# Second mixer of a two-layer image model: a third slot for the split rows, and its row steps in another order

**Profile.** One profiled execution on the slowest core, in us unless ns is written; L12 is line 12 of the kernel. 1 busy time (PEld: TensorE's weight loads), 2 busy tenths in 40 slices (PEclk: granted clock), 3 DMA queues, 4 the chain that ended last, 5 costly groups with the idle time before them and its releaser, 6 DMA issues.

```text
span 2728.1 us, 66251 instructions
## 1 busy us (share of the span) xinstructions
PE 2003.4 (73%) x26354; PEld 1633.2 (60%) x26354; DVE 1524.1 (56%) x4901; ACT 1167.8 (43%) x2192; POOL 1244.9 (46%) x1252
## 2 busy tenths in 40 slices
PE   3666433169999668898888888889885332499997
PEld 2555423157777557777777777777764232377775
DVE  4887742235666455565656555555555443266665
ACT  2332111056777544444444444444422110377775
POOL 2111255546877623343333333333331555477766
PEclk8777555579999878888888888888875555699999
DMA  6100011356666430000000000000000112566663
GB/s 137 39 20 20 17 52 53 133 169 193 208 205 205 127 71 3 3 3 2 3 3 3 3 3 3 3 3 3 2 3 6 47 52 67 176 205 210 206 201 124
DMA packets 99383, 203.48 MB, mean 75 GB/s; under 512 B 53158, under 2 KB 58911, under 8 KB 99096
## 3 DMA queue, kind: packets, MB, share of 16 engines
q10 hardware_dynamic: 21312, 102.00, 11.2%
q1 hardware_dynamic: 56024, 59.20, 8.1%
q0 software_dynamic: 21760, 38.33, 4.0%
HBM read 148.85 MB, written 52.58 MB: 74 GB/s over the span
## 4 chain that ended last, share of the span: by engine, by line
PE 38%; DVE 9%; ACT 8%; issue 5%; another core or an unknown queue 3%; DMA 1%; POOL 1%; SPq 0%; ACTq 0%; POOLq 0%; DVEq 0%
PE ps L1050 9%; PE ps L940 4%; PE ps L941 4%; PE ps L942 4%; ACT rounded L792 3%; PE ps L1082 3%; PE ps L1096 2%; ACT xn L834 2%; ACT arena L834 2%; PE ps L1053 1%; DVE arena L1171 1%; PE ps L972 1%; PE ps L1093 1%; DVE stats_y L1297 1%
## 5 line engine op out<-in xcount | busy, mean ns | idle before, releaser
L1050 PE MATMUL ps<-rounded 128*128 128x224 f32 (+1 forms) x2256 | 392.1, 321 | 67.6 <-ACT rounded L792 52.8
L1050 PEld LDWEIGHTS ps<-rounded 128*128 128x128 f32 x2256 | 345.6, 224 | 119.1 <-ACT rounded L792 76.8
L940 PE MATMUL ps<-rounded 97*128 97x512 f32 (+2 forms) x952 | 391.0, 411 | 11.2 <-issue 5.1
L941 PE MATMUL ps<-rounded 97*128 97x512 f32 (+2 forms) x952 | 376.7, 396 | 0.0
L942 PE MATMUL ps<-rounded 97*128 97x512 f32 (+2 forms) x952 | 376.1, 395 | 0.0
L572 POOL DMA_INDIRECT rows<-arena x256 | 246.7, 964 | 219.1 <-DVEq L1564 143.5
L770 ACT ACTIVATE rounded<-ps 128x512 fp32r<-128x512 f32 x444 | 267.4, 602 | 171.1 <-PE ps L942 141.8
L1631 DVE TENSOR_TENSOR rounded<-arena,rounded 128x512 fp32r<-128x512 f32 x296 | 221.9, 750 | 202.2 <-ACT arena L771 185.2
L604 POOL TENSOR_TENSOR rounded<-arena,rounded 128x512 fp32r<-128x512 f32 x148 | 192.4, 1300 | 170.9 <-DVE arena L1614 96.9
L771 ACT ACTIVATE arena<-ps 128x512 f32<-128x512 f32 x444 | 266.9, 601 | 0.0
L972 PE MATMUL ps<-gw,arena 97*128 97x4 f32 x512 | 113.2, 346 | 176.3 <-issue 104.9
(11 more groups left out here) (237 smaller groups left out, 4108.1 us busy)
## 6 DMA issues: line engine op xcount, KB each, us to landing
rounded<-weights_by_expert ACTq DMA_DIRECT2D x148, 673.0 KB
arena<-rows SPq DMA_DIRECT2D x74, 392.0 KB
rows<-xn SPq DMA_DIRECT2D x17, 392.0 KB
residual<-in_x SPq DMA_DIRECT2D x16, 384.0 KB, 6.4
residual<-after_ffn SPq DMA_DIRECT2D x16, 384.0 KB, 6.0
weights_by_expert<-rounded SPq DMA_DIRECT2D x8, 672.0 KB, 3.2
rows<-arena POOLq DMA_INDIRECT x256
after_ffn<-arena POOLq DMA_INDIRECT x148
```

What stands on the lines that cost most here:

```text
L940: pe.matmul(dst, left[0], right[0], start=start, stop=False)
L941: pe.matmul(dst, left[1], right[0], start=False, stop=False)
L1050: pe.matmul(dst[:, 0:w], x3[:, x_part, n, slot, tokens], wtap[:, w_part, n, y + 1, 0:w], start=(y == 0 and n == x_part == w_part == 0), st ...
```

**Old kernel.**

- median of three runs: 2728.49 us (2727.02 to 2729.85)
- the profiled execution: 2729.93 us, span 2728.1 us
- mean granted TensorE clock: 0.797
- TensorE matmul busy: 2003.4 us, 73% of the span
- VectorE / GpSimd / ScalarE busy: 1524.1 / 1244.9 / 1167.8 us
- first and last convolution matmul (L1050): 975.2 and 2006.5 us

**Task.**

```python
zxbcdt = xf @ W_in                       # xf: normalized tokens
z, xBC = zxbcdt[..., :192], zxbcdt[..., 192:416]
dt = softplus(zxbcdt[..., 416:] + dt_bias)
xBC = silu(depthwise_conv3x3(xBC) + b_conv)
x_inner, B, C = split(xBC)               # 12 heads of 16; 16 states
# scan in chunks of 16 tokens, per head:
y = (C B^T * exp(segsum(A dt))) (x_inner dt) + C state_in * exp(cumsum)
y = y + x_inner * D
y = layer_norm(y) * gamma + beta
x = x + (y * silu(z)) @ W_out
```

**Change tried.** The split rows get three slots instead of two (the arena shrinks by 1,400 words for it, an early tile of the first mixer and `xd` move to other memory) and are made seven steps ahead instead of three; `szt` gets three slots as well. The calls in the `step` of every engine are put in another order or into other steps: TensorE's `sums` follows the convolution, the two halves of `u_columns` come one step apart, ScalarE's shifted copies are spread over two steps, and VectorE's series for dt and the norms of y and of the tokens are spread over steps.

```diff
-ARENA = 20000
+ARENA = 18600
-SLOTS = 2
+SLOTS = 3
-HEAD, TAIL = 2 * Q, SIDE // 2
+HEAD, TAIL = 3 * Q, SIDE // 2
...
-        T_AHEAD, U_LAG = 3, 11
+        T_AHEAD, U_LAG = 7, 11
...
 # GpSimd step
                 if (c := quad(g, r, 4)) is not None:
+                    pool.wait_ge(s["cv_ev"], Q * c + Q)
+                    scaled(c, xd, d_par.unsqueeze(1).to_broadcast([P, Q, NH]), "xd")
                     steps_from(g, c, 0)
+                if (c := quad(g, r, 5)) is not None:
                     steps_from(g, c, 1)
-                if (c := quad(g, r, 5)) is not None:
                     scaled(c, xdt, dt[:, c % 2, :, :], "xdt")
...
-                if (c := quad(g, r, 9)) is not None:
-                    scale_and_bias(pool, ch, Q, c + 1, y_norm)
-                if (k := quad(g, r, -6)) is not None:
+                if (k := quad(g, r, 2 - T_AHEAD - 4)) is not None:
                     scale_and_bias(pool, ch, Q, LN_MIX1 + k + 1, token_norm)
 # ScalarE step, after
+  conv_tanh(r); decays(r-5); z_tanh 0 (r-4); affine 1 (r-U_LAG-1); spread (r+T_AHEAD);
+  z_tanh 1 (r-5); apply_norm y (r-10); affine 0 (r-U_LAG); exp (r-3);
+  shift_rest piece 0 (r+T_AHEAD-3); pair_decay(r-5); shift_rest pieces 1 to 3;
+  shift_most (r+T_AHEAD-1); apply_norm tokens (r+T_AHEAD+2)
 # TensorE step
                     conv(g, i)
-                if (c := quad(g, r, U_LAG)) is not None:
-                    u_columns(g, c, 0)
+                if (c := quad(g, r, 5)) is not None:
+                    sums(g, c)
                 if (q := quad(g, r, 4)) is not None:
                     z_columns(g, q, 0)
+                if (i := row(g, r, 6)) is not None:
+                    scan(g, i)
                 if (q := quad(g, r, 5)) is not None:
                     z_columns(g, q, 1)
                 if (k := quad(g, r, -T_AHEAD)) is not None:
                     to_columns(g, k)
-                if (i := row(g, r, 6)) is not None:
-                    scan(g, i)
-                if (c := quad(g, r, 5)) is not None:
-                    sums(g, c)
-                if (c := quad(g, r, U_LAG)) is not None:
-                    u_columns(g, c, 1)
                 if (c := quad(g, r, 14)) is not None:
                     project(g, c)
+                if (c := quad(g, r, U_LAG)) is not None:
+                    u_columns(g, c, 0)
+                if (c := quad(g, r, U_LAG + 1)) is not None:
+                    u_columns(g, c, 1)
                 if (i := row(g, r, 5)) is not None:
                     pairs(g, i)
 # VectorE step, after
+  conv_silu(r); time_steps_begin(r-3); time_steps 6 to 8 (r-4); weigh(r-5); gate 0 (r-13); low (r+T_AHEAD-1);
+  gather_state, gather_row, next_state, gather_skip, attend_mask (r-6; the mask r-5),
+      with time_steps 9 to 13 one behind each; attend(r-5); row_sums_y(r-6);
+  z_silu 0 (r-4); gate 1 (r-13); norm_y (r-9); z_silu 1 (r-5); add_output(r-14);
+  norm_x (r+T_AHEAD+3); time_steps 0 to 5 (r-3)
+            def row_sums_y(i):
+                ch.wait()
+                ch_norm.wait()
+                ch_norm.done(dve.bn_stats(stats_y[:, i % Q, :], yy[:, i // Q % 2, i % Q, :]))
```

More of the change, by code:

```diff
@@ L132, in metaformer @@
         xn = sb("xn", [P, SIDE, D])
+        with nc.sbuf_tensor("early", [P, 2 * SPLIT], F32) as early:
+            pass
         rounded = sb("rounded", [P, 2, SPLIT], F32R)
@@ L183, in metaformer @@
         vh = part(SIDE, D)
-        oh = part(SIDE, D)
+        oh = early[:, 2 * (WROW - 2):2 * (WROW - 2) + SIDE * D].rearrange("p (a b) -> p a b", b=D)
         yb = part(2, 2 * SIDE)
@@ L252, in metaformer @@
         xbc = part(2, Q, XB)
-        szt = part(2, 2, BANK)
+        szt = part(3, 2, BANK)
         yy = part(2, Q, INNER)
@@ L274, in metaformer @@
         xw = part(2, Q, NH, HD)
-        xd = part(2, Q, NH, HD)
+        xd = xn_flat[:, 2 * Q * D:2 * Q * D + 2 * Q * INNER].rearrange("p (c q h e) -> p c q h e", c=2, q=Q, e=HD)
         g4 = part(2, BANK)
@@ L667, in step @@
                 if (c := quad(g, r, 4)) is not None:
+                    pool.wait_ge(s["cv_ev"], Q * c + Q)
+                    scaled(c, xd, d_par.unsqueeze(1).to_broadcast([P, Q, NH]), "xd")
                     steps_from(g, c, 0)
+                if (c := quad(g, r, 5)) is not None:
                     steps_from(g, c, 1)
-                if (c := quad(g, r, 5)) is not None:
                     scaled(c, xdt, dt[:, c % 2, :, :], "xdt")
-                    pool.wait_ge(s["w"], g * NQ + (c + 1))
+                    pool.wait_ge(s["w"], c + 1)
                     scaled(c, xw, wdt[:, :, :], "xw")
+                if (c := quad(g, r, 10)) is not None:
+                    scale_and_bias(pool, ch, Q, c + 1, y_norm)
+                if (c := quad(g, r, 6)) is not None:
                     steps_from(g, c, 2)
-                    scaled(c, xd, d_par.unsqueeze(1).to_broadcast([P, Q, NH]), "xd")
-                if (c := quad(g, r, 6)) is not None:
+                if (c := quad(g, r, 7)) is not None:
                     steps_from(g, c, 3)
-                if (c := quad(g, r, 9)) is not None:
-                    scale_and_bias(pool, ch, Q, c + 1, y_norm)
-                if (k := quad(g, r, -6)) is not None:
+                if (k := quad(g, r, 2 - T_AHEAD - 4)) is not None:
                     scale_and_bias(pool, ch, Q, LN_MIX1 + k + 1, token_norm)
@@ L800, in shift_most, with shift_rest @@
                 moved(x3[third[3], :, 0, k % SLOTS, :], x3[third[0], :, 0, k % SLOTS, :], 1)
-            def shift_rest(g, k):
+            def shift_rest(g, k, pieces):
                 here = x3[:, :, 0, k % SLOTS, :]
[L804 to L807, removed]
+                for n in pieces:
+                    if n == 0:
+                        moved(x3[third[3], :, 1, k % SLOTS, :], here[third[1]], 1)
+                    else:
+                        half = (0, 1, 0)[n - 1]
+                        ins = moved(rest[third[n - 1], k % SLOTS, :].unsqueeze(1), here[third[2], half:half + 1], 1)
+                        if n == 3:
+                            ins.then_inc(s["x3"], 1)
             def conv_tanh(g, i):
@@ L839, in step @@
                     conv_tanh(g, i)
[L840 to L846, removed]
                 if (c := quad(g, r, 5)) is not None:
                     decays(g, c)
-                if (c := quad(g, r, U_LAG)) is not None:
-                    affine(g, c, 0)
                 if (q := quad(g, r, 4)) is not None:
                     z_tanh(g, q, 0)
-                if (q := quad(g, r, 5)) is not None:
-                    z_tanh(g, q, 1)
-                if (c := quad(g, r, U_LAG)) is not None:
+                if (c := quad(g, r, U_LAG + 1)) is not None:
                     affine(g, c, 1)
@@ L858, in step @@
                     spread(g, k)
[L859 to L862, removed]
+                if (q := quad(g, r, 5)) is not None:
+                    z_tanh(g, q, 1)
+                if (c := quad(g, r, 10)) is not None:
+                    apply_norm(lambda n: u4[:, n, :], lambda n: yy[:, c % 2, n, :], moments_y, s["rstd_y"], c + 1, s["u"])
+                if (c := quad(g, r, U_LAG)) is not None:
+                    affine(g, c, 0)
                 if (q := quad(g, r, 3)) is not None:
@@ L865, in step @@
                     act.activation(sp[:, 1, :], sp[:, 0, :], ACT.Exp, scale=-1.0).then_inc(s["exp_dt"], 1)
+                if (k := quad(g, r, 3 - T_AHEAD)) is not None:
+                    shift_rest(g, k, (0,))
+                if (i := row(g, r, 5)) is not None:
+                    pair_decay(g, i)
+                if (k := quad(g, r, 3 - T_AHEAD)) is not None:
+                    shift_rest(g, k, (1, 2, 3))
+                if (k := quad(g, r, 1 - T_AHEAD)) is not None:
+                    shift_most(g, k)
+                if (k := quad(g, r, 2 - T_AHEAD - 4)) is not None:
+                    rows_of = xr[:, k // NQ, k % NQ * Q:(k % NQ + 1) * Q, :]
+                    apply_norm(lambda n: xn[:, k % 2 * Q + n, :], lambda n: rows_of[:, n, :], moments, rstd_ready, LN_MIX1 + k + 1, s["ln"])
             steps_of_rows(step)
@@ L1043, in conv @@
                 for y in rows:
-                    slot = (h + y) // Q % SLOTS
+                    slot = (i + y) // Q % SLOTS
                     tokens = slice((h + y) % Q * P, ((h + y) % Q + 1) * P)
@@ L1252, in z_silu @@
                 dve.wait_ge(s["z_th"], g * (2 * NQ) + (2 * q + n + 1))
-                need(dve, s["gate"], g * NQ + (q - 1))
-                dve.scalar_tensor_tensor(szt[0:D, q % 2, n, :], thz[0:D, :], 1.0, bank(3)[0:D, :], ALU.add, ALU.mult).then_inc(s["z_ev"], 1)
+                need(dve, s["gate"], g * NQ + (q - 2))
+                dve.scalar_tensor_tensor(szt[0:D, q % 3, n, :], thz[0:D, :], 1.0, bank(3)[0:D, :], ALU.add, ALU.mult).then_inc(s["z_ev"], 1)
             def gate(c, n):
@@ L1259, in gate @@
                     dve.wait_ge(s["z_ev"], 2 * c + 2)
```

(63 more changed lines are left out.)

**Estimate beforehand.** TensorE was taken to set the second mixer's pace; a quad falls from 34.3 to 28.8 us, 5.5 us times 31 quads is 170 us, less some 5 us of lead-in: 2728 - 165 = 2563 us, range 2505 to 2645.

**Outcome.** The kernel now needs 7.1% less time.

The changed kernel takes 2534.1 us (2531.99 to 2538.47, four runs) against 2729.2 us for the kernel before on the same chip, a ratio of 0.9288, 95% interval [0.9272, 0.9304]: 195 us less, inside the predicted range and below its likeliest time. The profiled execution has a span of 2530.2 us (before: 2728.1).

A forecast was written before the change was run, and what follows sets the result against it.

The forecast's parts named there:

- The 3.11 us should vanish, and with them the half-speed stretch: Before a quad's first convolution row: copies made a quad ahead remove the 3.11 us wait and about 2.4 us of half-speed loss.
- half-speed term: Convolution behind the long hole: about 4.7 us at clock 0.50, rest of quad at 1.00; about 2.4 us a quad saved.
- hole term: TensorE's holes per quad: 1.80 us before the scan, 3.11 before the convolution, 0.37 before u's second transpose; all but 1.5 go.
- allowance for the holes that VectorE's crowded steps were to leave: Second mixer, per quad: 1.5 us kept for crowded VectorE steps and the exponential, mask and product between rows, giving 28.8 us.
- Sums behind the convolution and the spread series: Before the scan: these moves take VectorE's pile-up out of the step with the 1.80 us hole, where TensorE awaits the mask product.

**Why the prediction was right, and which steps of it failed.**

The forecast was 2563 us (2505 to 2645) for a measured 2534.1 us. The direction, the range and the bound held: TensorE sets the pace of the second mixer, the change adds no work to it, and the gain is TensorE's holes (idle time between two pieces of work) and the half-speed work that goes with them. The mixer goes through 32 quads of four image rows each.

**The main cause.** The change takes away most of TensorE's waits for the other engines and, with them, most of the work that TensorE did at half clock. From the first to the last convolution matmul the stage went from 1031.3 to 823.4 us, 208 us less. With TensorE's busy share and mean clock between 1066 and 1792 us (88.2% and 0.87 before, 97.2% and 0.99 after) taken for the whole stage, time in holes fell from 122 to 23 us and the loss from work at half speed from 118 to 8 us, each to within some 10 us; TensorE's work at full clock is the same in both, 791 and 793 us. The changed program starts its convolution 7 us later and takes 3 us longer after it (the prediction gave some 5 for that), which leaves the 198 us between the two spans. So about half of the gain is the clock, and most of that came with the last holes: with the third slot and the lead alone holes fell to 80 us, but the half-speed loss only to 107.

**"The 3.11 us should vanish, and with them the half-speed stretch" failed in its second part.** The prediction tied the half speed to the one long hole before the convolution. With the third slot and the lead alone that hole was gone, the holes of 1.80 us before the scan and 0.72 us before the second transpose of u remained, and the clock stayed at 0.88: the kernel took 2676.2 us, 44 us less than before and not the 149 us that separate holes would give (5.0 us x 31 quads, less 6 us of lead-in). The chip showed the same from the other side. With about 1.1 us more of holes a quad put into the changed kernel by useless work on ScalarE, the clock fell from 0.99 to 0.92 and the kernel took 2609 us; the half-speed loss rose by 61 us, the holes by 36. The kernel before had shown it too, outside the quad boundary that its holes were read from. In 13 of the 22 quads between 1066 and 1792 us the projection (L1118), which stands behind the scan and ahead of the long hole, took 2.95 to 3.73 us in place of 2.02, and the hole behind it was 1.38 us at most; only where the projection ran at full speed was that hole 2.3 to 3.1 us long. One projection of each kind, with the convolution behind the slow one; behind the fast one, at the boundary that the holes were read from, the hole was 3.11 us:

```profile
1364.92 3.65 PE L1118 MATMUL ps<-arena 96*128 96x96 f32 x16
...
1371.10 1.62 PE L1050 MATMUL ps<-rounded 128*128 128x236 f32 x6 [0.69 <-ACT rounded L792]
...
1530.96 2.02 PE L1118 MATMUL ps<-arena 96*128 96x96 f32 x16
```

**The half-speed term was mis-sized, and the hole term came out right by luck.** Half speed was to give 2.4 us x 31 = 74 us; measured 110. The 2.4 us were read off the convolution behind the hole, and the rest of the quad was held to run at full clock. But the projection and the pairs ran at half speed in most quads as well, and since the convolution waited for ScalarE's copies anyway, their slowness was hidden in the wait and counted as TensorE's busy time. The quad that the busy times were read from gave a better figure: 29.66 us busy at a mean clock of 0.89 is 26.4 us of work, near the 25.81 us busy of a clean quad after, where the prediction took 27.3. Holes were to give 3.1 us x 31 = 96 us (4.6 us a quad, of which 1.5 would stay); measured 99. Both of its figures were 0.8 us too large, which cancelled: that quad (34.3 us) was a long one, the average quad had 3.8 us of holes (122 us over 32 quads), and 0.7 us stayed.

**The allowance for the holes that VectorE's crowded steps were to leave was too large.** It was 1.5 us a quad; measured are 23 us over 32 quads, 0.7 us each, and most of that is not VectorE: of the 20 us that the waits list between 1066 and 1792 us, 4.5 us are the projection's wait for VectorE, the rest holes of up to 2.3 us with no waiting shown. VectorE did get busier, 1589.2 us in place of 1524.1 for the same 4,901 instructions, but little of it stood in TensorE's way.

**Sums behind the convolution and the spread series, as named, were not all that closed the scan's hole.** With the sums put back behind the scan the kernel took 2575.6 us, with the four row sums put back between the mask and its product 2608.9 us, against 2534.1: both moves are needed. They are not enough: the lead with these two moves alone took 2642.6 us. There, in the quad shown, four copies on ScalarE (2.87 us) stood ahead of the pair exponential that the scan's product needs, the projection waited 0.84 us for VectorE's product on z, which reads the PSUM bank that the projection writes, and the sums waited up to 1.0 us for VectorE's series for dt. And the new order with a lead of only three steps, the six copies in one run ahead of the convolution, took 2764.7 us, with a hole of 5.38 us in the quad shown. So the lead alone is worth 44 us less, the order with that short lead 39 us more, and both together 195 us less. How the new order would do with a short lead and the copies in their old places, and what each of its other moves is worth, was not tried.

The Trainium skill, TensorE: Matmul & The Clock Gate, Part 1, says of the clock that "the default state is throttled, and activity releases the throttle". The traces agree: in the changed kernel a quad with TensorE busy for 25.81 of its 26.09 us stands at 1.00, and in the kernel before the convolution right behind a hole, from 1504 to 1508 us, at 0.50.

**What to carry to other kernels.**

Before costing a change to a kernel that TensorE bounds, multiply TensorE's busy time by the granted clock of the same stretch: that is the work (785 to 794 us in all eight kernels here), and everything above it, holes and half speed together, is what better feeding can win. Here closing one of three holes gave 44 us, and putting one hole back into the finished order cost 44 to 83 us, so judge such changes together and not one by one. Read more than one or two quads before pricing a hole: the long hole here was 3.1 us in some quads and gone in others. Where the owner of a hole reads "issue", look which product ended just before the work began.

**What the runs showed of the hardware.**

- With a hole of 1.80 us before one scan of each quad and one of 0.72 us before the transposes of u, the mean clock was 0.88, and about 1.1 us more of holes a quad took the changed kernel's from 0.99 to 0.92. The clock fell behind the hole and not with it: in the quad shown the scan right after the 1.80 us still ran at full speed, and the projection behind it ran partly at half.
- The length of a hole alone did not decide. In the changed kernel with useless work on ScalarE, holes of 1.01 and 0.56 us (at 1086.81 and 1089.04 us) were followed by a clock of 1.00, and holes of 1.00 and 0.57 us (at 1114.34 and 1116.58 us) by one of 0.50. What else decides, these runs do not show.
- In the changed kernel ten holes of 0.9 to 2.3 us appear between 1066 and 1792 us, in a scan or before a pairs product or a transpose, in which no engine's result is waited for. Four of them were followed by a clock of 0.50 (2.31, 1.76, 1.47 and 1.17 us), the others by 1.00, one of 1.74 us among them; the quad with the 2.31 us took 31.02 us in place of 26.09. What makes these holes was not tried.
